# Summing the weighted values over sixteen heads by identity products on TensorE

**Profile.** The page is one execution under the profiler, slowest core; times in us unless marked ns, Lnnn a source line. Parts: engine busy times, 40 slices in busy tenths (PEclk is TensorE's granted clock), DMA queues, the critical chain, the costliest instruction groups (busy, mean ns, idle before and its releaser), DMA issues. The chain is left out here.

```text
span 2336.3 us, 39585 instructions
## 1 busy us (share of the span) xinstructions
PE 1729.0 (74%) x10236; PEld 976.5 (42%) x10236; DVE 1337.2 (57%) x2831; ACT 962.3 (41%) x2166; POOL 728.7 (31%) x790
## 2 busy tenths in 40 slices
PE   3293359997999899799951944999955555479998
PEld 3282125554555455455541832444423333234443
DVE  4021236665666566566641213666669999856666
ACT  1151116664665566566610522444421111134444
POOL 1504503342333323233225032101136667511110
PEclk9997569999999999999965976999965555589999
DMA  6122572423243342424261222000000000010000
GB/s 171 50 69 78 113 151 48 84 57 71 57 92 67 65 83 63 79 57 74 53 168 45 67 73 69 19 9 18 18 26 14 27 13 27 19 43 13 18 18 13
DMA packets 169188, 134.26 MB, mean 57 GB/s; under 512 B 15265, under 2 KB 162140, under 8 KB 167100
## 3 DMA queue, kind: packets, MB, share of 16 engines
q1 hardware_dynamic: 164936, 123.88, 23.3%
q0 software_dynamic: 4096, 8.40, 1.2%
HBM read 74.00 MB, written 57.41 MB: 56 GB/s over the span
## 5 line engine op out<-in xcount | busy, mean ns | idle before, releaser
L1540 DVE TENSOR_REDUCE s_row_max<-s_s_psum 128x1 f32<-128x384 f32 (+3 forms) x735 | 452.8, 638 | 229.8 <-PE s_s_psum L1345 219.6
L1469 ACT ACTIVATE s_prob<-s_sT_psum 128x512 f32<-128x512 f32 (+3 forms) x1040 | 398.3, 445 | 235.5 <-PE s_sT_psum L1359 227.6
L1357 PE MATMUL s_sT_psum<-s_qs,s_ks 99*128 99x512 bf16 (+3 forms) x1040 | 293.2, 305 | 37.4 <-issue 24.4
L1343 PE MATMUL s_s_psum<-s_ks,s_qs 96*128 96x128 bf16 (+3 forms) x1070 | 292.7, 306 | 34.3 <-DMA s_ks<-s_stack 15.6
L1359 PE MATMUL s_sT_psum<-causal_k,ident 128*128 128x128 bf16 x1040 | 221.4, 222 | 0.0
L1345 PE MATMUL s_s_psum<-causal_q,ident 128*128 128x128 bf16 x1070 | 212.1, 223 | 0.0
L1730 POOL TENSOR_TENSOR s_weighted<-s_prob,s_kv 128x2048 f32<-128x2048 f32 x33 | 179.3, 5432 | 72.3 <-ACT s_prob L1794 72.3
L1371 PE MATMUL s_pv_psum<-s_prob,s_va 128*32 128x512 f32 (+3 forms) x2072 | 197.7, 447 | 0.0
L194 POOL TENSOR_TENSOR s_var_eps<-s_mean_var,eps 128x4 f32<-128x4 f32 x37 | 7.4, 200 | 577.8 <-DVE s_mean_var L187 577.8
L1343 PEld LDWEIGHTS s_s_psum<-s_ks,s_qs 96*128 96x128 bf16 x1070 | 104.7, 99 | 195.4 <-issue 163.6
L743 PE MATMUL s_u_psum<-s_xT,s_w_up 128*128 128x512 f32 x328 | 170.4, 601 | 3.2 <-DVE s_gated L919 3.2
(11 more groups left out here) (198 smaller groups left out, 3043.4 us busy)
## 6 DMA issues: line engine op xcount, KB each, us to landing
s_stack<-s_parts SPq DMA_DIRECT2D x80, 192.0 KB, 2.8
s_qs<-s_stack SPq DMA_DIRECT2D x40, 384.0 KB, 10.2
s_ks<-s_stack SPq DMA_DIRECT2D x40, 384.0 KB, 11.6
s_stack<-s_parts SPq DMA_DIRECT2D x80, 128.0 KB, 2.8
s_x_in<-x_after SPq DMA_DIRECT2D x38, 256.0 KB, 2.9
s_w<-in_L_ffn_w SPq DMA_DIRECT2D x32, 256.0 KB
x_after<-s_x_out SPq DMA_DIRECT2D x24, 256.0 KB, 3.0
s_xs<-sorted_x SPq DMA_DIRECT2D x46, 128.0 KB, 2.1
```

Source lines behind the costliest of these rows:

```text
L1343: last = mm(out, qs[0:ROWS, par, c, pair, hp, qt * P:(qt + 1) * P], ks[0:ROWS, par, c, pair, 0:W], start=True, stop=True)
L1357: last = mm(out, ks[0:ROWS + 3, par, c, pair, kt * P:(kt + 1) * P], qs[0:ROWS + 3, par, c, pair, hp, q0:T], start=True, stop=True)
L1469: nc.scalar.activation(prob[:, (4 * kt + i) % 8, q0:T], sT_psum[:, i, q0:T], ACT.Exp, scale=SCALE)\
L1540: nc.vector.tensor_reduce(row_max[:, g % 2, 4 * qt + heads[0]:4 * qt + heads[-1] + 1], scores, AX.X, ALU.max)\
```

**Starting point.**

| What | Value |
|---|---|
| time, median of 3 runs | 2338.91 us (2335.02 to 2338.94) |
| the profiled execution's own time | 2338.06 us |
| its span in the profile | 2336.3 us |
| VectorE busy, 1900 to 2000 us | 96.56 of 100 us |
| GpSimd busy, same stretch | 66.11 us |
| TensorE busy, same stretch | 58.81 us, granted clock 0.50 |
| sum over the heads on VectorE (L1860) | 32 of 2284 ns, 73.1 us in all |
| product of exponentials and values on GpSimd (L1730) | 33 of 5432 ns |

**Computes.**

```python
att = jnp.einsum('bthd,btgd->bthg', q, k) / jnp.sqrt(jnp.float32(Dh))
att = jax.nn.softmax(att, axis=-1)
out = jnp.einsum('bthg,btgd->bthd', att, v)
out = out.reshape(B, T, D)
return out @ Wout + bout
```

**Change tried.** GpSimd writes the weighted values with g outermost instead of innermost. TensorE adds the sixteen slices of 128 columns in a PSUM bank of its own, each by a float32 product with the identity. VectorE keeps the sum of the exponentials, the reciprocal and the last product. ScalarE waits for the sum of the exponentials before it goes on, since VectorE no longer takes that sum after the weighted values.

```diff
-        mixed = mix_psum[:, H * H:H * H + W]
+        sum_psum = ps("sum_psum", [P, T], F32)
+        mixed = sum_psum[:, 0:W]
...
-                    p_ = prob[:, k].rearrange("p (h o g) -> p h o g", h=H, o=1).broadcast_to([P, H, DH, H])
-                    v_ = kv[:, j, W:2 * W].rearrange("p (o g d) -> p o d g", o=1, d=DH).broadcast_to([P, H, DH, H])
-                    tt(weighted[:, k].rearrange("p (h d g) -> p h d g", h=H, d=DH), p_, v_, ALU.mult)\
+                    p_ = prob[:, k].rearrange("p (h g o) -> p g h o", h=H, o=1).broadcast_to([P, H, H, DH])
+                    v_ = kv[:, j, W:2 * W].rearrange("p (g o d) -> p g o d", o=1, d=DH).broadcast_to([P, H, H, DH])
+                    tt(weighted[:, k].rearrange("p (g h d) -> p g h d", h=H, d=DH), p_, v_, ALU.mult)\
...
+                def mix_heads(n, k, first=False):
+                    pe.wait_ge(weighted_ready, n + 1)
+                    if not first:
+                        pe.wait_ge(heads_ready, n)
+                        pe.sem_inc(st.tick, 1)
+                    for g in range(H):
+                        last = mm(mixed, ident[:, :], weighted[:, k, g * W:(g + 1) * W], start=(g == 0), stop=(g == H - 1))
+                    last.then_inc(mixed_in_psum, 1)
...
                         finish(n, j % 2)
+                        mix_heads(n + 1, (j + 1) % 2)
                         if j == 0:
                             st.norm_transpose(pe, b + 1)
...
+                mix_heads(0, 0, first=True)
                 two_batches(pe, NB // 2, body)
...
+                        act.wait_ge(mix_step, 2 * n + 1)
                         act.wait_ge(weighted_ready, n + 1)
...
                 def add_up(n, k):
-                    dve.wait_ge(weighted_ready, n + 1)
+                    dve.wait_ge(prob_ready, n + 1)
                     mix.start(n)
-                    mix.mark(nc.vector.tensor_reduce(total[:, :], prob[:, k].rearrange("p (h g) -> p h g", h=H), AX.X, ALU.add))
-                    mix.after(nc.vector.tensor_reduce(mixed, weighted[:, k].rearrange("p (x g) -> p x g", g=H), AX.X,
-                                                      ALU.add))
+                    mix.after(nc.vector.tensor_reduce(total[:, :], prob[:, k].rearrange("p (h g) -> p h g", h=H), AX.X, ALU.add))
                     mix.after(nc.vector.reciprocal(inv_total[:, :], total[:, :]))
+                    dve.wait_ge(mixed_in_psum, n + 1)
+                    dve.sem_inc(st.tick, 1)
```

More of the change, by code:

```diff
@@ L1677, in head_mixing_stage @@
         mix_step = sem("mix_step")
+        mixed_in_psum = sem("mixed_in_psum")
         heads_ready = sem("heads_ready")
@@ L1836, in _ @@
                 score = Chain(dve, score_step, 3)
-                mix = Chain(dve, mix_step, 3)
+                mix = Chain(dve, mix_step, 2)
                 def compare(n, j):
```

**Predicted.** A four-engine chain was taken as the bound: 2 x 16.5 + 5.14 = 38.1 us, up to 40.9, for four tiles against 37.41, 6 to 28 us more over eight batches; forecast 2354 us, range 2305 to 2425 us.

**After the run.** New time over old: 1.0136, so slower.

| | before | after |
|---|---|---|
| median of 4 runs | 2338.93 us | 2367.60 us |
| lowest to highest | 2335.02 to 2339.15 us | 2366.45 to 2377.58 us |
| profiled execution, its span | 2338.06 us, 2336.3 us | 2368.34 us, 2366.5 us |
| first to last heads_out (32 tiles) | 1744.91 to 2032.06 us: 287.15 us | 1748.92 to 2062.52 us: 313.60 us |

The kernel is slower: ratio 1.0136, 95% interval 1.0107 to 1.0165. Of the 30.2 us between the spans, 313.60 - 287.15 = 26.45 us lie between the first and the last heads_out of the stage (VectorE's product that ends a tile), and 4.0 us ahead of the first.

The account below looks back on a forecast made before the run.

Parts of the forecast that it names:

- The chain as the new bound: Attention tiles: a chain across four engines replaces VectorE as bound; the loop for two tiles takes 16.5 to 17.9 us.
- The full clock at 80% busy: TensorE in this stage: busy about 80% with the products, it keeps full clock, as 1.00 with 16.54 of 20 us busy.
- A mixture of the two clock levels: TensorE's clock between full and half: would cost less than the over 250 us more at half clock.
- The price of a product: Identity products on TensorE: 0.28 to 0.37 us each, 4.5 to 5.9 us for sixteen; 12.7 us at half clock.
- weigh takes 5.43 us: GpSimd's weigh in each tile: counted at 5.43 us, its length before the change, within the 11.7 us ahead of the products.
- handing over: Between engines in the two-tile loop: 0.3 us, the forecast's own estimate.
- The layer norm's delay counted once in a batch: Once in four tiles the layer norm delays weigh: 11.40 us instead of 6.26, 5.14 more.

**Why the prediction was right in direction, in part by luck, and too small.**

The change made the kernel 28.7 us slower (2338.93 to 2367.60 us); 15 us were forecast. **The main cause is TensorE's granted clock:** it fell towards half around TensorE's waits, and the sixteen identity products of a tile, which now stand on the chain to VectorE's work on the tile after next, took 5.6 and 6.2 us in two of a batch's four tiles instead of 3.84 us. With spare products in these waits and nothing else changed, the granted clock in 260 us of the stage rose from 0.82 to 0.99, and the kernel took 2333.93 us, 33.7 us less, a little under the kernel before.

- *The chain as the new bound: right.* The forecast put VectorE alone at 28.3 us for four tiles and took a loop over four engines as the bound. VectorE waits 92.5 us in the stage for the products, and with four of the sixteen left in, the kernel took 2322.3 us in one run.
- *The full clock at 80% busy: the step that failed.* The forecast counted on a granted clock of 1.00, because TensorE would be busy about 80% of the time and had kept 1.00 in a stretch of another stage with 16.54 of 20 us busy. Here TensorE was busy for 206.55 of 260 us, 79%, and the clock was 0.82. A busy share does not tell how the waits lie; one here is 4.93 us long. Part of the share is also the slow clock itself: at 3.84 us each, the stage's 33 sets of products would have taken 126.7 us instead of 166.5. A mixture of the two clock levels was named and given no price; it cost about 4.1 us in a batch (5.57 + 6.20 instead of 3.81 + 3.84 us), some 33 us in eight. The Trainium skill (TensorE: Matmul & The Clock Gate, What's actually happening) says that the slow clock is the state at rest and that activity releases it; the trace agrees, with 0.82 against 0.99 when the waits are filled.
- *The price of a product: too high at both levels.* At the full clock 0.28 to 0.37 us was expected, and 3.84 / 16 = 0.24 us was measured. The sum of 4.5 to 5.9 us for sixteen held the measured mean of 5.05 us only because the lower clock made up for it. At the half clock 12.7 us for sixteen was expected; with four left in, at a granted clock of 0.53, these took 2.07 us, which would make some 8.3 us for sixteen (an estimate).
- *"weigh takes 5.43 us": wrong.* GpSimd's product of exponentials and values took 4.06 us in the new order, and 4.05 us with that order alone and the sum left on VectorE. Before, GpSimd read the values in steps of 8 float32, 32 bytes; after, side by side. The Trainium skill (GPSIMD Engine Reference, Performance pitfalls for Q7 kernels) says that reads in steps over 8 bytes cost about half more for each element; the two traces show a third more, 5.43 against 4.06 us, but the other operand is read in another order too, and no run parts the two.
- *The order of work on TensorE: missed.* The transposes for the next batch's norm stand behind the products, which wait for GpSimd's norm and weigh; ScalarE's copy, the latent and the projection, and so the second tile's products, follow late. With the transposes moved ahead alone the kernel took 2352.53 us, 15.1 us less. Moving only the exponentials ahead on ScalarE gave 3.6 us: TensorE's queue, not the missing exponentials, was the limit. With spare products in the waits as well, the kernel with the transposes ahead took 2327.16 us, 6.8 us less than the one with spare products alone; the spare products do not stand at the same places in the two, and the clock was 0.95 against 0.99, so the 6.8 us are not the order's alone.
- *The layer norm's delay counted once in a batch: supported.* The forecast added 5.14 us for it to two rounds of the loop. A round is compare and the exponentials (6.26 us), weigh, 0.3 us for handing over, and the products. With weigh and the products as measured at the full clock that is 2 x (6.26 + 4.06 + 0.3 + 3.84) + 5.14 = 34.1 us for four tiles. With the transposes first and spare products in most of the waits a batch took 9.32 + 10.22 + 8.84 + 6.72 = 35.1 us, with one set of products still slow; that kernel took 2327.16 us, 11 us less than before.

The direction was luck in part: the same 34.1 us are less than the 37.4 us that a batch took before, so at the full clock and with right lengths the forecast's own sum gives a faster kernel; with the waits filled the change did measure 0.2% faster than the kernel before (ratio 0.9976, 0.9964 to 0.9988). "Slower" came true through the clock, which the forecast had decided would hold. The 38.1 to 40.9 us forecast for a batch held the measured 40.63 us at its upper end, through errors that partly cancelled: weigh and the products were priced too high, the clock and the order too low. The 15 us lay near the middle of that band.

Some 4 us more were lost ahead of the first heads_out, VectorE's product that ends a tile. The stage's first `compare` already began 2.1 us later (1729.29 us before, 1731.41 us after); as it began at 1733.46 us in the kernel that has the new order alone, whose code is the same up to there, this differs from one execution to the next. The other 1.9 us lie in the first tile, whose sixteen products took 5.93 us.

**What to carry to other kernels.**

When work moves to TensorE and onto a chain that waits for other engines, price it at both clock levels and look at where its waits lie, not at the busy share of the stage. Then read the in-order queue behind the new wait: what stands after it (here the next batch's transposes) is held up as well, and may be put ahead of it. A new data order can change the speed of every engine that touches it, so look at each: here the writer became faster and, where VectorE kept the sum, the reader slower.

**What was not expected of the hardware.**

- Sixteen identity products in a row took 3.84 us, 0.24 us each, at the full clock, while the product with the output weights and that of its bias, at the same clock, started 0.42 us apart (2016.66 and 2017.08 us in the batch shown).
- A VectorE sum over 16 values that lie 128 float32 apart took 3.62 us, against 2.28 us over neighbours, both for 2,048 values in a row.
- GpSimd's product of 2,048 values took 5.43 us in the one order and 4.06 us in the other.
- More work on TensorE made the kernel faster: 280 spare products in the stage, two records each, took TensorE's busy time from 206.55 to 250.28 of 260 us, and the kernel from 2367.6 to 2333.9 us.
